# First stage of a four-layer model: weighted sums over the raw windows, group norm on the sums, value projection last

### What is the reference?

```python
def _L0_conv_ref(x, w_qkv, b_qkv):
    ...
    qkv = jnp.einsum('nchw,dc->ndhw', x, w_qkv) + b_qkv[None, :, None, None]
    ...   # Q, K, V: 128 channels each; Kp, Vp: padded by 2 with zeros
    k_win = ...  # the 5x5 window of K round each position
    v_win = ...  # the same of V
    scores = jnp.einsum('ngdhw,ngdhwk->nghwk', qh, kh)
    scores = jnp.where(m_win[None, None], scores, -jnp.inf)
    att = jax.nn.softmax(scores, axis=-1)
    out = jnp.einsum('nghwk,ngdhwk->ngdhw', att, vh)
    return out.reshape(N, OUTC, H, W)
...
x = x + _L0_conv_ref(_gn(x), L0_conv_w_qkv, L0_conv_b_qkv)
x = _L1_conv_ref(x, ...)                 # attention over 256 pooled keys
t = _to_tokens(x)
t = t + _L2_attn_ref(_ln_t(t), ...)      # causal attention, 8 heads of 128
t = t + _L2_ffn_ref(_ln_t(t), ...)       # experts
t = t + _L3_attn_ref(_ln_t(t), ...)      # state space layer
t = t + _L3_ffn_ref(_ln_t(t), ...)       # experts
```

### What was edited?

The values are no longer made per window before the sums. The host lays out each group's raw, zero-padded windows with the positions first; they are loaded, 256 KB a group, into four buffers, and the probabilities weight this raw input for all heads and all 128 channels. ScalarE copies all sums out in one instruction of 128x1024 that also applies the group norm by scale and bias, and TensorE then projects to values, in four products of 32 output columns and 256 moving columns, one turn later than before (group n - 4 in turn n, behind the transposes and ahead of the scores). VectorE picks heads from PSUM. In the third stage the causal mask product goes from bf16 to F32R, and the score row of over 512 keys is split into two equal parts, not into 512 and a rest. Some semaphores are merged.

```diff
-        vw = sb("vw", [P, 2, NB // 2, P], where=sA)
-        od = sb("od", [P, 2, 2, NB, QB], where=sA)
+        xwin = sb("xwin", [P, WINS, NB // 2, P], where=sA)
+        gshift = sb("gshift", [P, B], where=sA)
+        uT = sb("uT", [P, 2, H0, NB, QB], where=sA)
...
+        def scored(s):
+
+            hf, g, t = tile_of(s)
+            if hf == 0:
+                return ps[:, s % 4:s % 4 + 1, 0:(t + 1) * P]
+            return ps[:, 2 * (s % 2):2 * (s % 2) + 2, 0:(t + 1) * P // 2]
...
+            def windows(n):
+
+                wait(sp, pv0_done, n - WINS + 1)
+                sp.dma_start(xwin[:, n % WINS, :, :], A["xwin"][n]).then_inc(d_win[n % WINS], 16)
+
+            for n in range(WINS):
+                windows(n)
...
+            for n in range(WINS, GROUPS):
+                windows(n)
...
-                def values(n):
-
-                    b, i = divmod(n, NB)
-                    wait(pe, v0_out, n)
-                    for m in range(NB // 2):
-                        j = ORDER[2 * m]
-                        mm = pe.matmul(ps[:, 3, m * P:(m + 1) * P],
-                                       xband[:, b % 2, i, BS * j:BS * j + 2 * WIN, :].rearrange("p x y -> p (x y)"),
-                                       w0[:, 2 * P:3 * P], start=True, stop=True)
-                    mm.then_inc(v0_mm, 1)
-
                 def weighted(n):
 
                     wait(pe, pt_out, n + 1)
-                    wait(pe, v0_out, n + 1)
-                    wait(pe, od_out, n)
+                    pe.wait_ge(d_win[n % WINS], 16 * (n // WINS + 1))
+                    wait(pe, u0_out, n)
                     for m in range(NB // 2):
                         for u in range(2):
                             keys = slice(u * KB, (u + 1) * KB)
-                            mm = pe.matmul(ps[:, 4 + u, m * P:(m + 1) * P], vw[keys, n % 2, m, :], probT[keys, n % 2, m, :],
+                            mm = pe.matmul(ps[:, 4 + u, m * P:(m + 1) * P], xwin[keys, n % WINS, m, :], probT[keys, n % 2, m, :],
                                            start=True, stop=True)
                     mm.then_inc(pv0_done, 1)
+
+                def values(n):
+
+                    wait(pe, u0_out, n + 1)
+                    wait(pe, upd_ready, n)
+                    for g in range(4):
+                        rows = slice(g * 2 * D0, (g + 1) * 2 * D0)
+                        mm = pe.matmul(ps[rows, 3, 0:2 * P], w0[:, 2 * P + g * 2 * D0:2 * P + (g + 1) * 2 * D0],
+                                       uT[:, n % 2, 2 * g:2 * g + 2, :, :].rearrange("p h s q -> p (h s q)"), start=True, stop=True)
+                    mm.then_inc(v0_mm, 1)
...
-                for n in range(GROUPS + LAG0):
+                for n in range(GROUPS + LAG0 + 1):
                     old = n - LAG0
-                    if old >= 0:
+                    if 0 <= old < GROUPS:
                         transposes(old)
-                        values(old)
+                    if old >= 1:
+                        values(old - 1)
                     if n in FOLD_AT:
                         fold(FOLD_AT.index(n))
...
-                    for c in range(0, keys, TT):
-                        w = min(TT, keys - c)
-                        dst = ps[:, s % 4 if hf == 0 else 2 * (s % 2) + c // TT, 0:w]
+                    w = keys // (hf + 1)
+                    for c in range(0, keys, w):
+                        dst = ps[:, s % 4 if hf == 0 else 2 * (s % 2) + c // w, 0:w]
                         last = c + w == keys
                         in_parts(pe, dst, qh[:, p, qs], ql[:, p, qs], xh[:, c:c + w], xl[:, c:c + w], stop=not last)
                         if last:
-                            mm = pe.matmul(dst[:, w - P:w], identb[:], cmask[:], start=False, stop=True)
+                            mm = pe.matmul(dst[:, w - P:w], identr[:], cmask[:], start=False, stop=True)
                     mm.then_inc(sc_mm, 1)
 
                 def transposes(s):
...
+                    dve.scalar_tensor_tensor(gshift[:, images], gmean[:, images], -1.0, grstd[:, images], ALU.mult, ALU.mult)\
+                       .then_inc(gst_ready, 1)
...
-                    wait(dve, od_out, n + 1)
+                    wait(dve, v0_mm, n + 1)
                     wait(dve, x0_done, n - 1)
-                    even, odd = (od[:, n % 2, h, :, :].rearrange("p s q -> p (s q)") for h in range(2))
+                    even, odd = (ps[:, 3, h * P:(h + 1) * P] for h in range(2))
...
-                for n in range(GROUPS + LAG0 + 1):
-                    if n >= LAG0 + 1:
-                        own_heads(n - LAG0 - 1)
+                for n in range(GROUPS + LAG0 + 2):
+                    if n >= LAG0 + 2:
+                        own_heads(n - LAG0 - 2)
                     if n < GROUPS:
                         below_max(n)
...
-                def copy_values(n):
-                    wait(act, v0_mm, n + 1)
-                    wait(act, pv0_done, n - 1)
-                    act.activation(vw[:, n % 2, :, :].rearrange("p m c -> p (m c)"), ps[:, 3, :], ACT.Copy).then_inc(v0_out, 1)
-
-                def copy_own(n):
-
-                    wait(act, pv0_done, n + 1)
-                    wait(act, upd_ready, n - 1)
-                    for k in range(P // 32):
-                        r = slice(32 * k, 32 * (k + 1))
-                        own = ps[r, 4:6, :].rearrange("p u (m c) -> p (u m) c", c=P)[:, :, r].rearrange("p s (h q) -> p s h q", q=QB)
-                        ins = act.activation(od[r, n % 2, :, :, :].rearrange("p h s q -> p s h q"), own, ACT.Copy)
-                    ins.then_inc(od_out, 1)
+                def copy_sums(n):
+
+                    b = n // NB
+                    act.wait_ge(pv0_done, n + 1)
+                    act.wait_ge(gst_ready, 3 if b == 0 else 6)
+                    wait(act, v0_mm, n - 1)
+                    act.activation(uT[:, n % 2, :, :, :].rearrange("p h s q -> p s h q"),
+                                   ps[:, 4:6, :].rearrange("p u (m h q) -> p (u m) h q", h=H0, q=QB),
+                                   ACT.Identity, bias=gshift[:, b:b + 1], scale=grstd[:, b:b + 1]).then_inc(u0_out, 1)
...
-                        copy_own(n - LAG0 - 1)
+                        copy_sums(n - LAG0 - 1)
                     if LAG0 <= n < GROUPS + LAG0:
                         copy_probT(n - LAG0)
-                        copy_values(n - LAG0)
...
+    padded = np.pad(f("x"), ((0, 0), (0, 0), (2, 2), (2, 2)))
+    wins = np.stack([np.stack([padded[:, :, BS * i:BS * i + WIN, BS * j:BS * j + WIN] for j in ORDER], 1) for i in range(NB)], 1)
+    wins = wins.reshape(B, NB, NB // 2, 2, C, WIN, WIN).transpose(0, 1, 3, 6, 5, 2, 4).reshape(B, NB, P, NB // 2, C)
```

More of the change, by code:

```diff
@@ L39 @@
 GROUPS = B * NB
+WINS = 4
 ORDER = [0, 2, 1, 3, 4, 6, 5, 7]
@@ L123, in build @@
         bproj = sb("bproj", [P, 1])
-        cmask = sb("cmask", [P, P], BF16)
+        cmask = sb("cmask", [P, P], F32R)
+        identr = sb("identr", [P, P], F32R)
         sel = sb("sel", [PARTS * E, E, P], BF16)
@@ L375, in build @@
             "qm_ready", "s0_ready", "sub_done", "exp_done", "rsum0_ready", "norm0_done", "upd_ready"))
-        pt_mm, pt_out, v0_mm, v0_out, pv0_done, od_out, x0_done = (sem(n) for n in (
-            "pt_mm", "pt_out", "v0_mm", "v0_out", "pv0_done", "od_out", "x0_done"))
+        pt_mm, pt_out, v0_mm, pv0_done, u0_out, x0_done = (sem(n) for n in (
+            "pt_mm", "pt_out", "v0_mm", "pv0_done", "u0_out", "x0_done"))
+        d_win = [sem(f"d_win{k}") for k in range(WINS)]
         th_mm, th_out, pg_mm, pg_out, pg_ready, gT_mm, gT_out = (sem(n) for n in (
@@ L387, in build @@
             "wy_mm", "wy_out", "bmv_ready", "bstd_ready", "bn_ready", "bn_out"))
-        mean_mm, dev_done, sq_done, var_mm, std_done, xn_done, xh_done = (sem(n) for n in (
-            "mean_mm", "dev_done", "sq_done", "var_mm", "std_done", "xn_done", "xh_done"))
+        mean_mm, sq_done, var_mm, std_done, xn_done, xh_done = (sem(n) for n in (
+            "mean_mm", "sq_done", "var_mm", "std_done", "xn_done", "xh_done"))
         centre_ready = sem("centre_ready")
@@ L411, in build @@
             "wl_out", "b2_ready"))
-        fold_ready, taps_h_ready, taps_ready, ones_ready = (sem(n) for n in (
-            "fold_ready", "taps_h_ready", "taps_ready", "ones_ready"))
+        taps_h_ready, taps_ready, ones_ready = (sem(n) for n in (
+            "taps_h_ready", "taps_ready", "ones_ready"))
         xr_done, xrh_ready, xrl_ready, xo_left, dt_mm, dt_out = (sem(n) for n in (
@@ L421, in build @@
             "au_ready", "ein_mm", "ein_out", "gt_mm", "gm_out", "xw_ready", "ns_mm", "st_ready", "xd_ready"))
-        ld_mm, le_out, m_ready, yi_mm, yd_mm, yg_out, ysq_done, ss_mm, ystd_ready, wo_mm, xo_sum = (sem(n) for n in (
-            "ld_mm", "le_out", "m_ready", "yi_mm", "yd_mm", "yg_out", "ysq_done", "ss_mm", "ystd_ready", "wo_mm", "xo_sum"))
```

(32 more changed lines are left out.)

### Where does the old version spend its time?

The page is one execution under the profiler, slowest core; times in us unless marked ns, Lnnn a source line. Parts: engine busy times, 40 slices in busy tenths (PEclk is TensorE's granted clock), DMA queues, the critical chain, the costliest instruction groups (busy, mean ns, idle before and its releaser), DMA issues.

```text
span 598.0 us, 11267 instructions; the slowest of 8 cores (593.0 to 598.0 us)
## 1 busy us (share of the span) xinstructions
PE 544.6 (91%) x4214; PEld 416.5 (70%) x4214; DVE 408.0 (68%) x737; ACT 379.4 (63%) x816; POOL 224.1 (37%) x258
## 2 busy tenths in 40 slices
PE   2798999999969698889999999999999899987997
PEld 2577888888853354567778888888675489655775
DVE  2468798889944354567777766676366759847985
ACT  2357788788772466467677665665575665338995
POOL 2334555465633543012233322233520038404932
PEclk9969999999997799999999999999998999989999
DMA  7800000000000000000000000020071000000000
GB/s 193 260 1 2 2 3 3 2 2 2 3 2 9 9 2 0 1 1 1 2 1 2 0 1 1 1 73 1 1 257 45 1 2 1 0 1 1 0 2 18
DMA packets 7085, 13.57 MB, mean 23 GB/s; under 512 B 3848, under 2 KB 5344, under 8 KB 6648
## 3 DMA queue, kind: packets, MB, share of 16 engines
q1 hardware_dynamic: 7032, 12.86, 7.1%
HBM read 12.33 MB, written 0.26 MB: 21 GB/s over the span
## 4 chain that ended last, share of the span: by engine, by line
PE 76%; DVE 7%; ACT 5%; issue 4%; POOL 3%; DMA 2%; PEldq 1%; PEld 1%; SPq 1%; DVEq 0%; POOLq 0%; ACTq 0%
PE ps L310 12%; PE ps L312 11%; PE ps L311 11%; PE ps L854 6%; PE ps L615 5%; PE ps L649 5%; PE ps L636 4%; PE ps L626 2%; POOL prob L2120 2%; DMA wmaskf<-in_wmask 2%; PE ps L697 2%; PE ps L584 1%; PE ps L773 1%; PE ps L728 1%; PE ps L784 1%
## 5 line engine op out<-in xcount | busy, mean ns | idle before, releaser
L2153 POOL TENSOR_SCALAR prob<-prob,rsum 128x128 f32<-128x128 f32 (+3 forms) x64 | 47.9, 748 | 135.2 <-DVE rsum L1418 135.2
L306 DVE TENSOR_TENSOR pTl<-ps,pTh 128x512 fp32r<-128x512 f32 (+2 forms) x96 | 50.3, 552 | 48.1 <-ACT pTh L1907 48.0
L1739 ACT ACTIVATE od<-ps 32x256 f32<-32x256 f32 x128 | 48.0, 375 | 33.5 <-PE ps L649 32.4
L2082 POOL TENSOR_TENSOR prob<-prob,sum 128x512 f32<-128x512 f32 x32 | 34.4, 1076 | 71.0 <-DVE sum L1258 71.0
L1907 ACT ACTIVATE pTh<-ps 128x512 fp32r<-128x512 f32 (+2 forms) x96 | 43.6, 490 | 26.1 <-PE ps L854 24.8
L1898 ACT ACTIVATE prob<-ps,nmax 128x128 f32<-128x128 f32 (+3 forms) x64 | 47.6, 744 | 8.4 <-DVE nmax L1411 8.0
L306 DVE TENSOR_TENSOR moe_hl<-moe_h,moe_hh 128x512 fp32r<-128x512 f32 x48 | 47.2, 1007 | 8.0 <-ACT moe_hh L1979 6.4
L1411 DVE TENSOR_REDUCE nmax<-ps 128x1 f32<-128x128 f32 (+3 forms) x64 | 47.8, 748 | 0.2 <-PE ps L844 0.2
L854 PE MATMUL ps<-ident,prob 128*128 128x128 f32 x288 | 43.2, 277 | 0.9 <-POOL prob L2153 0.8
L649 PE MATMUL ps<-probT,vw 64*128 64x128 f32 x512 | 38.1, 289 | 4.0 <-ACT vw L1730 3.9
L615 PEld LDWEIGHTS ps<-k,qm 64*64 64x64 f32 x1024 | 33.7, 139 | 11.5 <-issue 11.5
(11 more groups left out here) (334 smaller groups left out, 1477.3 us busy)
## 6 DMA issues: line engine op xcount, KB each, us to landing
moe_w<-in_moe_w SPq DMA_DIRECT2D x2, 2048.0 KB, 11.7
X<-in_x SPq DMA_DIRECT2D x4, 512.0 KB, 9.6
wqkvT<-in_wqkv SPq DMA_DIRECT2D x1, 1536.0 KB, 11.9
moe_w<-in_moe_w SPq DMA_DIRECT2D x2, 512.0 KB
taps<-in_taps SPq DMA_DIRECT2D x1, 928.0 KB
wmaskf<-in_wmask SPq DMA_DIRECT2D x1, 768.0 KB, 9.7
wproj<-in_wproj SPq DMA_DIRECT2D x1, 512.0 KB, 12.0
phi_low<-pg SPq DMA_DIRECT2D x4, 64.0 KB, 1.9
```

Of the source, the lines that this page charges most:

```text
L306: return eng.tensor_tensor(dst, whole, high.bitcast(F32), ALU.subtract)
L1739: ins = act.activation(od[r, n % 2, :, :, :].rearrange("p h s q -> p s h q"), own, ACT.Copy)
L2153: pool.tensor_scalar(pr, pr, rsum2[:, s % 4:s % 4 + 1], 1.0, ALU.mult, ALU.mult).then_inc(nm_done, 1)
```

### How fast was the old version?

| | before |
|---|---|
| time, median of 3 (lowest to highest) | 598.82 us (598.64 to 600.4) |
| the profiled execution: time, span of the slowest core | 599.97 us, 598.0 us |
| TensorE, VectorE, ScalarE, GpSimd busy over the span | 544.6, 408.0, 379.4, 224.1 us |
| the same, 100 to 140 us (first stage) | 39.98, 35.30, 31.02, 21.47 us of 40 |
| granted TensorE clock, mean; 100 to 140 us | 0.974; 1.00 |
| HBM read | 12.33 MB |
| line 697, 128x512 products of the second stage, full width, 8 in 16 records | 9.5 us busy, mean 725 ns |
| line 844, 128x128 masks of the third stage, bf16 | 64, mean 230 ns |
| line 312, 128x128 and 128x256 products of scores, F32R | mean 274 and 279 ns |

### What happened to the run time?

Run time went up by 7.6%.

The kernel after the change takes 645.9 us (median of 5 runs) against 598.8 us before: 1.076 times the time, with an interval from 1.0735 to 1.079. The profiled execution took 645.91 us, its slowest core 643.9 us. In some runs the cores of a die show a lower clock and a longer time: such runs are left out of the ranges, the ratios and the times of the experiments (642.5 to 646.1 us for the changed kernel), and since the kernel before had such cores in all seven of its runs on the chip of the experiments (611 to 615 us, its other cores 592 to 599), times there are set against the 598.8 us above.

A forecast was written before the change was run, and what follows sets the result against it. TensorE was taken to bound the first stage at 3.87 us a group. 598.8 + 28 (ring) + 8.7 (pads, low parts) + 3 (third stage, tail) = 638.5; predicted 638 us, range 618 to 655.

The forecast's parts named there:

- a ring of waits through VectorE's order: First stage: value product ahead of the scores waits for VectorE's read behind its softmax work; 4.9 us a turn against 3.87.
- Less work on TensorE: First stage: four 32-column value products overlap and take 0.5 us against 0.89 before, 0.4 less a group.
- the hand-overs around it: First stage, around the value product: signalling between engines, put at about 0.1 us a turn.
- the plain turns: First stage: some 27 of 32 groups run in the ring at 1.04 us more each, 28 us.
- VectorE's pads and low parts: First stage: three pads of 2.06 us and four low-part subtractions of 0.64 now lie in the ring, 8.7 us.
- the tail: End of the first stage: a longer tail, put at 1 us.
- The granted clock: TensorE: a lower granted clock in its new gaps, named as lying above the sum, with no size given.
- A term that was right by luck: First stage: VectorE's two head selections take 0.72 us of the turn, from 115.41 to 116.13.
- The term with the wrong sign: Third stage: mask product in F32R and even split of the score row come to about +2 us.
- The step that failed: Third stage: each of 64 mask products costs some 0.05 us more in F32R.
- the case without VectorE's hold: First stage: if VectorE's reading does not hold the next values, 0.4 us a group is saved, about 589 us; faster 0.09.

### Why was the prediction right?

The forecast was slower, 638 us with a range of 618 to 655; measured were 645.9, against 598.8 before.

**The main cause: a ring of waits through VectorE's order.** The new value product stands ahead of the scores on TensorE and waits until VectorE has read the previous one. VectorE does that only behind the maxima, subtraction, sum and reciprocal that follow the previous scores. In the trace after the change TensorE waited 40.6 us for VectorE at this product, in 24 waits, and a plain turn went from 3.94 to 5.16 us; the first stage became 44.1 us longer. With VectorE's reading of the values (its two picks of the heads) one turn earlier and every instruction kept, this wait was gone and the stage 33.8 us shorter (616.6 us in all). With the value product moved behind the scores on TensorE, again with every instruction kept, the stage was 47.4 us shorter, and the kernel took 603.0 us. The kernel before, with its value product made to wait for the picks and nothing else changed, took 736.0 us; its ring goes through ScalarE's copies of the heads, so it shows what such a wait does and not the route through VectorE's order.

**Why the wait cannot simply be dropped.** All values go to one PSUM bank. The Trainium skill, PSUM — Partial Sum Buffer, section "PSUM bank collisions raise a hardware error", says to guard PSUM by bank and quadrant and not by address, so the free half of the bank is no second buffer either. No run here shows it.

**Less work on TensorE did not count.** The step from products of 128 columns to four side by side in column groups paid off: 0.64 us on the chain, where the four full-width ones of half the length took 0.89. By an estimate from that step, four of double length would take 1.78, so the groups ran 2.8 times as fast. The prediction had put them at 0.5. The Trainium skill, TensorE: Matmul & The Clock Gate, section "Measured speedup vs the span model", has a measured 2.38 times for three column groups of 32 at 512 columns; the trace agrees in kind. But TensorE was busy 26.88 us of 40 in the stage. An engine that waits gains nothing from a shorter product.

**The terms of the sum.** The ring was put at 4.9 us a turn and measured 5.16. The value product took 0.64 instead of 0.5; the hand-overs around it and the picks came to some 0.5 (0.09, 0.03, 0.14 and 0.25 us on the chain) where 0.1 was allowed; against that, the mask of 0.22 us dropped out of the ring. The first stage was put at +38 (28 for the plain turns, 8.7 for VectorE's pads and low parts, 1 for the tail), and it was +44.1. Within it, the loop from its first to its last score product went from 143.8 to 193.4 us on the slowest core of each kernel, +49.6, of which 26 turns with 1.22 us each are 31.7 and the pads and low parts 8.7; I did not split the other 9. The granted clock of 0.91 to 0.97 in the stage, against 1.00 before, lies in that direction, as the prediction had named it. The loop started 4.0 us earlier (16.8 against 20.8 us, where the slowest core before had got its window mask late), and the tail from the last scores to the second stage was not 1 us longer but 1.5 shorter (14.7 against 16.2 us).

**A term that was right by luck.** The picks were put at 0.72 us from one pair of rows, and took 0.38 and 0.35 us, 0.73 together. But that pair was not typical of the kernel before: its picks took 0.60 and 0.86 us in the mean, 1.46 together, and the second one 1.03 in the median. With the mean the ring would have come out at 5.65 us a turn. The low value came true with picks that read PSUM, which the prediction did not use.

**The term with the wrong sign.** The third stage was put at +2 us, 0.05 more for each of the 64 masks in F32R less 1.3 for the even split of the score row. The step that failed is the 0.05, the difference between F32R products of 128 columns (274 ns) and the bf16 mask (230 ns) before. The mask in F32R took 229 ns in the mean of its records. On the chain, where the step counts, it took 0.07 us before (at 300.32 and 301.65 us) and 0.06 after (at 342.99 and 346.48; 0.11 at 348.63). So the type cost next to nothing, and the stretch from the first to the last mask became 1.8 us shorter.

**What the prediction left out: a second hold behind the first.** ScalarE's copy of all sums is one instruction of 1.21 us that starts only when the weighted sums end, and the value product needs it. In the changed kernel it was hidden behind VectorE. With the picks one turn earlier it held TensorE 17.9 us in 25 waits, and the turn stayed at 4.44 us. So the 589 us that the prediction gave for the case without VectorE's hold could not have come from that alone. With both hidden, by the value product behind the scores, the slowest core spanned 601.0 us, and 587.2 came only on the one core with a clock of 0.975.

**What was no cause.** The window loads (8.4 MB more; 2.6 us median from issue to landing, with four buffers ahead) cost nothing that shows: with the last 28 of 32 left out the kernel took 643.0 us in its one run, inside the 642.5 to 646.1 with them.

### What carries over to other kernels?

When a change lets a product wait on a reader in another engine, walk round the ring: list what that reader does in its own order between the last product on which it waits and the read, add the products between, and compare the sum with the turn. Here it was 4.9 against 3.9 us, from rows of the kernel before, and gave the sign before the run. Take each duration from a group's mean and not from one row. The cure is an order, not less work: issue the read before the long block on the reading engine, or the waiting product behind an independent one that covers the wait; and after the first ring is open, look for the next hold at the same product.

### What did the runs show that I had not expected?

A stall can have a second price, in the clock. In the changed kernel TensorE idles 1.44 us at the value product in a plain turn, and the granted clock of the loop was 0.95 to 0.96 on all cores, against 1.00 before. With the wait in the kernel before it idles 2.6 to 3.0 us in a turn, the granted clock was 0.81 from 60 to 260 us, and the same score product appears with 1.15 us in one turn and 1.97 in another; the kernel lost 137 us against 598.8 (123 against its median of 613.2 on that chip) where 49 to 57 had been expected from full-clock rows. Idle time alone does not set the clock: with the picks early TensorE waited 17.9 us from 60 to 185 us and had 1.00 on all cores in the loop, and with the value product behind the scores it waited 7.4 us from 60 to 170 us and had 0.97. Why the second was lower stays open.

VectorE's picks are steady when they read PSUM, and when they read SBUF they are not. Before, the two groups of 32 took 604 and 858 ns in the mean, with single ones at 340 and 350; after, 380 and 351. A second pick before and one after, each beside a GpSimd instruction (start us, us, engine, line):

```profile
118.37 1.05 POOL L2082 TENSOR_TENSOR prob<-prob,sum 128x512 f32<-128x512 f32 x1 [3.06 <-DVE sum L1258]
118.55 1.01 DVE L1242 SCALAR_TENSOR_TENSOR upd<-od,parity,upd 128x128 f32<-128x128 f32 x1
...
181.89 1.04 POOL L2095 TENSOR_TENSOR prob<-prob,sum 128x512 f32<-128x512 f32 x1 [3.52 <-DVE sum L1280]
182.14 0.35 DVE L1264 SCALAR_TENSOR_TENSOR upd<-ps,parity,upd 128x128 f32<-128x128 f32 x1
```

The first ends at 119.56 us, 0.14 after the GpSimd instruction; at 78.96 and 115.78 us, with no GpSimd instruction running, it took 0.35. The Trainium skill, SBUF — State Buffer, section "SBUF: two separate sides", says that a VectorE instruction with two SBUF inputs and a GpSimd one that reads SBUF exclude each other on a shared pair of ports. The trace agrees for the second pick: 1.01 us with two SBUF inputs, and 0.35 with one of them in PSUM. The first pick, which reads one tensor and per-partition scalars, was longer beside GpSimd as well (0.79 us at 60.89, with a GpSimd instruction from 60.55 to 61.59), so two tensor inputs are not the whole condition here. No run moves the inputs alone.

On the chip of the experiments the start of the second stage told more than the whole time did, and its median over the eight cores more than the slowest core: the slowest core before starts its second stage 4.6 us behind the median of the eight.
